# Ten selected tables instead of eleven, a three-part bottom product and unused products in TensorE's waits, in a recommendation tower

### What does this kernel compute?

```
e = stack([tbl_i[ids[:, i]] for i in range(26)], axis=1)     # 512 x 26 x 128
all_emb = concatenate([bottom[:, None, :], e], axis=1)       # 512 x 27 x 128
gram = einsum('bfd,bgd->bfg', all_emb, all_emb)
z = gram[:, triu_i, triu_j]                                  # 351 pairs
h = concatenate([z, bottom], axis=1)                         # 512 x 479
h = maximum(h @ W_top1 + b_top1, 0)                          # 512 wide
h = maximum(h @ W_top2 + b_top2, 0)                          # 256 wide
y = h @ W_top3
```

### What does the change do?

Of the eleven tables of 1000 rows only the last ten are selected; the first joins the gathered ones, which makes 16 gathers for each block, 64 in all. The bottom vector and its weights are split into high and low fp32r parts, and `base` becomes three fp32r products instead of one fp32 product; the low part is made by VectorE in a new step, `low`. A new step, `spin`, issues products whose result nothing reads, 22 in all. The turns of the third and fourth blocks and the Gram slices have other places in ORDER. The first row of ids is loaded into the buffer of the bottom weights instead of one of its own.

```diff
+HOT_MAX = 10
...
-    hot = [i for i, h in enumerate(heights) if h == HOT_ROWS]
+    hot = [i for i, h in enumerate(heights) if h == HOT_ROWS][-HOT_MAX:]
...
-    ("turn", 1, 2), ("hot", 7), ("turn", 1, 3), ("turn", 1, 4), ("hot", 8), ("turn", 2, 0), ("hot", 9),
-    ("turn", 2, 1), ("turn", 2, 2), ("hot", 10),
-
-    ("gram", 0, 0), ("gram", 0, 1), ("base", 0), ("gram", 0, 2), ("gram", 0, 3), ("turn", 2, 3), ("gram", 0, 4),
-    ("gram", 0, 5), ("turn", 2, 4), ("gram", 0, 6), ("gram", 0, 7), ("wrap", 0), ("gram", 1, 0), ("gram", 1, 1),
-    ("gram", 1, 2), ("gram", 1, 3),
-
-    ("pairs", 0), ("gram", 1, 4), ("gram", 1, 5), ("layer1", 0, 0), ("gram", 1, 6), ("layer1", 0, 1),
-    ("layer1", 0, 2), ("gram", 1, 7), ("layer1", 0, 3), ("gram", 2, 0), ("gram", 2, 1), ("hidden", 0), ("wrap", 1),
-    ("turn", 3, 0), ("layer2", 0),
-
-    ("pairs", 1), ("base", 1), ("layer1", 1, 0), ("gram", 2, 2), ("layer1", 1, 1), ("gram", 2, 3),
-    ("layer1", 1, 2), ("gram", 2, 4), ("layer1", 1, 3), ("gram", 2, 5), ("gram", 2, 6), ("gram", 2, 7),
-    ("hidden", 1), ("wrap", 2), ("turn", 3, 1), ("layer2", 1),
-
-    ("pairs", 2), ("turn", 3, 2), ("base", 2), ("layer1", 2, 0), ("layer1", 2, 1), ("turn", 3, 3),
-    ("layer1", 2, 2), ("layer1", 2, 3), ("turn", 3, 4), ("hidden", 2), ("gram", 3, 0), ("gram", 3, 1),
-    ("layer2", 2),
-
-    ("gram", 3, 2), ("gram", 3, 3), ("base", 3), ("gram", 3, 4), ("gram", 3, 5), ("gram", 3, 6), ("gram", 3, 7),
-    ("wrap", 3), ("pairs", 3), ("layer1", 3, 0), ("layer1", 3, 1), ("layer1", 3, 2), ("layer1", 3, 3),
-    ("hidden", 3), ("layer2", 3),
+    ("turn", 1, 2), ("hot", 7), ("turn", 1, 3), ("hot", 8), ("turn", 1, 4), ("hot", 9),
+
+    ("spin", 0, "G", 3), ("gram", 0, 0), ("gram", 0, 1), ("turn", 2, 0), ("gram", 0, 2), ("gram", 0, 3), ("low", 0),
+    ("base", 0), ("gram", 0, 4), ("gram", 0, 5), ("turn", 2, 1), ("gram", 0, 6), ("gram", 0, 7), ("wrap", 0),
+    ("gram", 1, 0), ("spin", 0, "A", 2), ("gram", 1, 1), ("spin", 0, "A", 2),
+
+    ("pairs", 0), ("gram", 1, 2), ("turn", 2, 2), ("layer1", 0, 0), ("gram", 1, 3), ("layer1", 0, 1),
+    ("gram", 1, 4), ("layer1", 0, 2), ("gram", 1, 5), ("layer1", 0, 3), ("gram", 1, 6), ("hidden", 0),
+    ("gram", 1, 7), ("layer2", 0), ("wrap", 1), ("turn", 2, 3), ("turn", 2, 4),
+
+    ("pairs", 1), ("base", 1), ("layer1", 1, 0), ("gram", 2, 0), ("gram", 2, 1), ("layer1", 1, 1), ("gram", 2, 2),
+    ("gram", 2, 3), ("layer1", 1, 2), ("gram", 2, 4), ("layer1", 1, 3), ("gram", 2, 5), ("gram", 2, 6),
+    ("hidden", 1), ("gram", 2, 7), ("layer2", 1), ("wrap", 2), ("turn", 3, 0),
+
+    ("pairs", 2), ("turn", 3, 1), ("low", 3), ("base", 2), ("layer1", 2, 0), ("layer1", 2, 1), ("layer1", 2, 2),
+    ("layer1", 2, 3), ("turn", 3, 2), ("hidden", 2), ("spin", 3, "G", 1), ("layer2", 2), ("turn", 3, 3),
+    ("turn", 3, 4), ("spin", 3, "G", 3),
+
+    ("gram", 3, 0), ("gram", 3, 1), ("gram", 3, 2), ("gram", 3, 3), ("base", 3), ("gram", 3, 4), ("gram", 3, 5),
+    ("gram", 3, 6), ("gram", 3, 7), ("wrap", 3), ("spin", 3, "A", 7), ("pairs", 3), ("spin", 3, "G", 2),
+    ("layer1", 3, 0), ("layer1", 3, 1), ("layer1", 3, 2), ("layer1", 3, 3), ("spin", 3, "G", 2), ("hidden", 3),
+    ("layer2", 3),
...
+            def spin(bank, count):
+                for _ in range(count):
+                    nc.tensor.matmul(bank, w1_hi[0:KP, 0, 0:P], w1_hi[0:KP, 0, :], start=True, stop=True)
...
+                elif name == "spin":
+                    pe.wait_ge(w1_hi_ok, 1)
+                    if step[2] == "A":
+                        if s >= 1:
+                            pe.wait_ge(h1_lo_ok, HALVES * s)
+                        spin(psA[:], step[3])
+                    else:
+                        if s >= 1:
+                            pe.wait_ge(gram_out, s)
+                        spin(psG[:, 0, :], step[3])
...
-                        pe.wait_ge(wb_in, 16)
+                        pe.wait_ge(wb_hi_ok, 1)
+                        pe.wait_ge(wb_lo_ok, 1)
...
-                    nc.tensor.matmul(psB[:], bot_t[:, s, :], wb[:], start=True, stop=False)
+                    pe.wait_ge(bot_lo_ok, 1 + (s == T - 1))
+                    nc.tensor.matmul(psB[:], bot_hi[:, s, :], wb_hi[:], start=True, stop=False)
+                    nc.tensor.matmul(psB[:], bot_hi[:, s, :], wb_lo[:], start=False, stop=False)
+                    nc.tensor.matmul(psB[:], bot_lo[:, s, :], wb_hi[:], start=False, stop=False)
...
+                        act.wait_ge(wb_in, 16)
+                        nc.scalar.activation(wb_hi[:], wb[:], ACT.Copy).then_inc(wb_hi_ok, 1)
...
+            def low(t0, t1):
+                dve.wait_ge(emptied, NTH["turn", t1 - 1, 0] + 1)
+                src = emb[:, t0:t1, 0:P * F].rearrange("p t (b f r) -> p f t b r", f=F, r=R)[:, 0]
+                nc.vector.tensor_tensor(bot_lo[:, t0:t1].rearrange("p t (b r) -> p t b r", r=R), src,
+                                        bot_hi[:, t0:t1].rearrange("p t (b r) -> p t b r", r=R).bitcast(F32),
+                                        ALU.subtract).then_inc(bot_lo_ok, 1)
...
+                    dve.wait_ge(wb_hi_ok, 1)
+                    nc.vector.tensor_tensor(wb_lo[:], wb[:], wb_hi[:].bitcast(F32), ALU.subtract).then_inc(wb_lo_ok, 1)
...
+                elif name == "low":
+                    low(s, T - 1 if s == 0 else T)
```

More of the change, by code:

```diff
@@ L149, in dlrm @@
         ident = sb("ident", [P, P])
-        bot_t = sb("bot_t", [P, T, P])
+        bot_hi = sb("bot_hi", [P, T, P], F32R)
+        bot_lo = sb("bot_lo", [P, T, P], F32R)
+        wb_hi = sb("wb_hi", [P, N1], F32R)
+        wb_lo = sb("wb_lo", [P, N1], F32R)
         emb = sb("emb", [P, T, SPAN])
@@ L155, in dlrm @@
         spread = sb("spread", [P, IDS, B], I32)
-        first_ids = sb("first_ids", [1, B], I32)
         first_row = sb("first_row", [1, B], F32R)
@@ L218, in dlrm @@
         wb_in = sem("wb_in")
+        wb_hi_ok = sem("wb_hi_ok")
+        wb_lo_ok = sem("wb_lo_ok")
+        bot_lo_ok = sem("bot_lo_ok")
         b2_clear = sem("b2_clear")
@@ L288, in load_ids @@
                              ids_hot[k:k + 1, :].to_broadcast((P, B))).then_inc(spread_in[k % IDS], 16)
-            sp.dma_start(first_ids[:], ids_hot[0:1, :]).then_inc(first_in, 16)
+            sp.dma_start(wb[0:1, :].bitcast(I32), ids_hot[0:1, :]).then_inc(first_in, 16)
             sp.dma_start(idx[:], ids.rearrange("p (t f) -> p t f", f=TABLES)).then_inc(ids_in, 16)
@@ L305, in _ @@
                                  w2.rearrange("(c k) n -> k c n", k=P)).then_inc(w2_in, 16)
+                    sp.wait_ge(first_ok, 1)
                     sp.dma_start(wb[:], w_bottom).then_inc(wb_in, 16)
@@ L343, in _ @@
         def _(pe):
+            def spin(bank, count):
+                for _ in range(count):
+                    nc.tensor.matmul(bank, w1_hi[0:KP, 0, 0:P], w1_hi[0:KP, 0, :], start=True, stop=True)
             pe.wait_ge(ones_ok, 1)
             pe.wait_ge(first_ok, 1)
-            nc.tensor.matmul(psA[:], ones_row[:], first_row[:], start=True, stop=True)
+            nc.tensor.matmul(psA[:], ones_row[:], first_row[:], start=True, stop=True).then_inc(first_ps, 1)
             nc.tensor.matmul(psG[:, 0, :], ones_row[:], first_row[:], start=True, stop=True).then_inc(first_ps, 1)
@@ L478, in columns @@
                 if k == 0:
-                    act.wait_ge(first_ps, 1)
+                    act.wait_ge(first_ps, 2)
                     src = psG[:, 0, :]
@@ L529, in _ @@
                     if step[2] == 0:
-                        nc.scalar.activation(bot_t[:, s, :], fill(n)[:, 0:P], ACT.Copy)
+                        nc.scalar.activation(bot_hi[:, s, :], fill(n)[:, 0:P], ACT.Copy)
                     dst = emb[:, s, 0:P * F].rearrange("p (b f r) -> p f b r", f=F, r=R)
@@ L604, in _ @@
             dve.wait_ge(first_in, 16)
-            nc.vector.tensor_copy(first_row[:], first_ids[:]).then_inc(first_ok, 1)
+            nc.vector.tensor_copy(first_row[:], wb[0:1, :].bitcast(I32)).then_inc(first_ok, 1)
             columns(0)
```

### What does the profiler show before the change?

One profiled execution on the slowest core, in us unless ns is written; L12 is line 12 of the kernel. 1 busy time (PEld: TensorE's weight loads), 2 busy tenths in 40 slices (PEclk: granted clock), 3 DMA queues, 4 the chain that ended last, 5 costly groups with the idle time before them and its releaser, 6 DMA issues.

```text
span 119.1 us, 3235 instructions
## 1 busy us (share of the span) xinstructions
PE 97.7 (82%) x1391; PEld 73.4 (62%) x1391; DVE 73.3 (62%) x97; ACT 60.6 (51%) x107; POOL 59.6 (50%) x68
## 2 busy tenths in 40 slices
PE   0349999389999999999689556999999989439891
PEld 0138686178878878676556455677678766427480
DVE  6599999998899999999875051136036121141022
ACT  4247979554998997996680221055037350040210
POOL 2777767777777777777776777760000000000000
PEclk9999999959999999999999999999999999975559
DMA  2999999999967778311211211211000000000000
GB/s 39 211 284 357 337 195 296 265 354 327 337 198 243 179 273 211 128 47 44 72 44 44 70 51 50 66 50 28 0 6 0 0 6 6 0 6 0 0 0 1
DMA packets 8113, 14.36 MB, mean 120 GB/s; under 512 B 1668, under 2 KB 3970, under 8 KB 8099
## 3 DMA queue, kind: packets, MB, share of 16 engines
q1 hardware_dynamic: 6179, 10.22, 28.6%
q0 software_dynamic: 1920, 3.94, 12.0%
HBM read 14.14 MB, written 0.00 MB: 119 GB/s over the span
## 4 chain that ended last, share of the span: by engine, by line
PE 42%; POOL 33%; issue 15%; DMA 4%; ACT 2%; DVE 2%; SPq 0%; ACTq 0%
POOL rows L337 33%; PE psX L397 6%; PE psG L397 5%; PE psB L430 4%; PE psB L408 3%; PE psB L435 3%; PE psX L367 3%; PE psB L431 3%; PE psB L455 3%; PE psA L443 3%; DMA rows<-tbl,idx 2%; PE psF L379 2%; PE psB L456 2%; PE psB L460 2%; DMA idx<-ids 2%
## 5 line engine op out<-in xcount | busy, mean ns | idle before, releaser
L337 POOL DMA_INDIRECT rows<-tbl,idx x60 | 58.8, 979 | 19.6 <-issue 17.7
L584 DVE TENSOR_TENSOR onehot<-spread,psB 128x2048 fp32r<-128x2048 int32 (+2 forms) x20 | 36.8, 1881 | 0.8 <-PE psX L367 0.8
L367 PE MATMUL psF<-onehot,hot_hi 128*128 128x512 f32 (+1 forms) x40 | 12.1, 449 | 2.5 <-ACT hot_hi L474 2.5
L569 DVE TENSOR_TENSOR hot_lo<-raw,hot_hi 128x512 fp32r<-128x512 f32 x22 | 14.2, 685 | 0.0
L367 PE MATMUL psX<-onehot,hot_hi 128*128 128x512 f32 (+1 forms) x48 | 13.9, 434 | 0.0
L474 ACT ACTIVATE hot_hi<-raw 128x1024 fp32r<-128x1024 f32 x11 | 11.7, 1060 | 2.2 <-DMA raw<-tbl 2.2
L367 PE MATMUL psX<-onehot,hot_lo 128*128 128x512 f32 (+1 forms) x48 | 12.2, 396 | 0.0
L367 PEld LDWEIGHTS psF<-onehot,hot_hi 128*128 128x128 f32 (+1 forms) x40 | 7.9, 213 | 5.3 <-issue 3.2
L533 ACT ACTIVATE emb<-psF 128x512 f32<-128x512 f32 (+2 forms) x14 | 7.2, 525 | 7.7 <-PE psF L379 7.7
L367 PEld LDWEIGHTS psX<-onehot,hot_hi 128*128 128x128 f32 (+1 forms) x48 | 9.4, 208 | 2.5 <-DVE onehot L584 0.3
L659 DVE TENSOR_TENSOR h_lo<-psA,h_hi 128x256 fp32r<-128x256 f32 x8 | 3.0, 420 | 12.7 <-ACT h_hi L560 12.7
(11 more groups left out here) (82 smaller groups left out, 127.5 us busy)
## 6 DMA issues: line engine op xcount, KB each, us to landing
raw<-tbl SPq DMA_DIRECT2D x11, 448.0 KB
spread<-ids_hot SPq DMA_DIRECT2D x10, 256.0 KB, 5.1
rows<-tbl,idx POOLq DMA_INDIRECT x60, 4.3
w_raw<-w_pairs SPq DMA_DIRECT2D x1, 702.0 KB
raw<-tbl SPq DMA_DIRECT2D x11, 52.0 KB
w_raw<-w_top SPq DMA_DIRECT2D x1, 512.0 KB, 9.4
bot<-bottom SPq DMA_DIRECT2D x1, 256.0 KB, 6.6
wb<-w_bottom SPq DMA_DIRECT2D x1, 256.0 KB, 9.9
```

What stands on the lines that cost most here:

```text
L337: nc.gpsimd.indirect_dma_start(rows[:, s % 2, f - 1, :], None, tables[table], bass.IndirectOffsetOnAxis(idx[:, s, table:table + 1], 0)).th ...
L367: last = nc.tensor.matmul(fill(n), part[0:kr, k % SPLIT, b, :], onehot[0:kr, k % 2, b, :], start=(b == 0 and part is hot_hi), stop=(b == S ...
L569: nc.vector.tensor_tensor(hot_lo[:, k % SPLIT, b0:b1], raw[:, k % RAW, b0:b1], hot_hi[:, k % SPLIT, b0:b1].bitcast(F32), ALU.subtract).the ...
L584: nc.vector.tensor_tensor(onehot[:, k % 2, lo:hi, :], bass.AP(src.tensor, src.offset, [list(src.ap[0]), [0, hi - lo], [1, B]]), bass.AP(ro ...
```

### How long did it take before?

| | before |
|---|---|
| median of 3 runs | 122.15 us |
| profiled execution, its own time | 120.95 us |
| its span in the profile | 119.1 us |
| mean granted TensorE clock | 0.943 |
| TensorE, VectorE, ScalarE, GpSimd busy | 97.7, 73.3, 60.6, 59.6 us |
| chain that ended last | TensorE 42%, GpSimd 33%, issue 15% of the span |

### What did the forecast say?

VectorE's masks were taken to set the pace until about 43 us, then TensorE. 122.15 - 5.8 (table) + 2.1 (turns, transposes) - 4.1 (clock) = 114.35, plus 0.9 overrun: 115.2 us, range 112.5 to 118.6.

### Did it help?

New time over old: 0.9361, so faster.

| | before | after |
|---|---|---|
| median of 10 runs each | 121.98 us | 113.69 us |
| lowest, highest | 120.47, 124.09 us | 113.13, 115.35 us |
| ratio, 95% interval | | 0.9361 [0.9309, 0.9414] |
| profiled execution, its own time | 120.95 us | 114.06 us |
| its span | 119.1 us | 112.3 us |

The kernel is 6.4% faster.

A forecast was written before the change was run, and what follows sets the result against it.

The forecast's parts named there:

- The dropped table: Selection stage: with one table fewer selected, Gram work can start about 5.8 us earlier, after the tenth selection.
- The moved turns as a pure cost: Busy middle: third block's turns, three times 0.6 us, plus 0.3 us for extra transposes, give back 2.1 us.
- 0.9 us for unused products that overrun: Allowance added to the summed time for unused products that last longer than the waits they fill: 0.9 us.
- The bottom product: Base product: three fp32r products (0.86 us) replace two passes (1.03 us), so it costs nothing.
- The clock at the end: Last 13.4 us: unused products in the wait keep the clock up; 9.77 us of TensorE work shrinks 42%, 4.1 us.
- The gathers: GpSimd: four more gathers at 1.25 us push the last rows to about 88 us, before their turn near 92 us.
- The sum: Whole kernel: 122.15 - 5.8 + 2.1 - 4.1 = 114.35 us, plus 0.9 us of overrun, gives 115.2 us.
- a falling clock: End of the kernel: if the clock falls despite the unused products, the time is 118 to 119 us.
- Its way to a slower kernel: Clock falls and all 22 unused products, about 0.22 us each, lie on the path, adding 4.8 us: 123.3 us.
- the pace of the selections: Kernel before, ahead of 43 us: VectorE's one-hot masks set one selected table every 4.7 us.
- almost without a gap from 43 us on: Kernel before: TensorE works almost without a gap from about 43 us to the end.

The follow-up runs named there:

- two variants of the new kernel with the same order of tables and turns: Kernel after without the eleven unused products of the last block (median 119.68 us), and without the eleven ahead of the last block's Gram work (114.66 us).

### Why was the prediction right, and which of its steps were off?

The forecast was 115.2 us, in a range of 112.5 to 118.6 us; 113.69 us was measured, 0.9361 of the time before [0.9309, 0.9414]. The direction and the two causes were right. The main cause of the outcome is the earlier start of the Gram work, 7.0 us in the two profiled executions (62.69 us before, 55.67 us after), by the dropped table together with the moved turns; the clock at the end, behind the last Gram product, adds 3.6 us, and 3.8 us are given back in the middle, from the first to the last Gram product (7.0 - 3.8 + 3.6 = 6.8 us, the spans' difference). The 7.0 us belong to this pair of executions: two variants of the new kernel with the same order of tables and turns started the Gram work at 57.69 and 57.88 us, behind waits of over 3 us for rows, and the kernel before with unused products added only behind its Gram work started it at 65.99 us, so that other pairs of traces give 4.8 to 10.3 us.

**The dropped table, forecast 5.8 us.** The size was near, the reason half right. With the eleventh selection put back into the new kernel, the Gram work started 5.06 us later, one period of VectorE's masks, and the time rose to 117.23 us, by 3.5 us. But the forecast took it that the Gram work could follow as soon as the tenth selection was done. With the turns of the third block put back in their old places, and still ten selected tables, TensorE stood 4.62 us waiting for gathered rows in the profiled execution, ran on at a granted clock of 0.50 and began the Gram work at 64.84 us; the kernel took 121.05 us (lowest 118.75). Since TensorE works through its list in order, those turns made the Gram work of the first block wait for rows of the third. The remaining 2 us of the earlier start are there with eleven tables as well (60.73 us against 62.69 us). By the traces, 1.2 us are VectorE's last masks, which began earlier: the first masks by 0.4 us, and no 0.76 us for VectorE behind a fourth selection at the lower clock. The other 0.75 us are the turns out of the way, with the 1.09 us wait for rows that one of them had. That the fourth selection ran at the upper clock is luck of this execution: in the two variants named above the same wait ahead of it was longer and its products slower.

**The moved turns as a pure cost, forecast 2.1 us, with 0.9 us for unused products that overrun.** This is the step that failed in kind: the turns' move was booked only as work added to the middle, while it is what lets the dropped table count. As a cost it was near: the middle grew by 3.78 us against 3.0 us forecast. TensorE was busy 4.07 us longer in it (39.95 us against 35.88 us). Some of that is the unused products: without the eleven ahead of the last block's Gram work, the stretch from the first Gram product to the end took 55.3 us instead of 56.6 us, in one execution.

**The bottom product, forecast to cost nothing.** Right for its work: in the chain that ended last, the fp32 product of the third block took 0.87 us and the three fp32r products 0.69 us (three times 0.23). Missed was a new wait: in the first block TensorE stood 0.89 us until VectorE had made the low part. The forecast called the fp32 product two passes, after the two records that the profile shows of it. "FP8 and Floating Point Precision" of the Trainium skill, section "TensorE Precision Notes", says that a true fp32 product is four passes through the array; the trace is near that, since four times 0.23 us is 0.92 us and 0.87 us was measured.

**The clock at the end, forecast 4.1 us.** The mechanism is shown from both sides. Without the eleven unused products of the last block the stretch behind the last Gram product took 15.12 us at a granted clock of 0.66; in the kernel before with just these added it took 11.57 us at 1.00; the kernels before and after took 15.22 and 11.66 us. In every execution the mean granted clock is lower without these products (0.929 to 0.970 in the new kernel, 0.914 to 0.958 in the old) than with them (0.984 to 1.0, and 0.971 to 0.986). The size was 0.5 us too large, though TensorE's own work shrank even by 4.3 us: from 9.80 us to 5.50 us, which is its 8.67 us in that stretch less 3.17 us of unused products. What was left out is the rest of the stretch, in which TensorE waits for copies by ScalarE and VectorE or does unused products: it grew from 5.42 us to 6.16 us. "TensorE: Matmul & The Clock Gate" of the Trainium skill, section "HAM oscillation — how this bites in real kernels", tells how waits between bursts of products bring the clock down; the trace agrees in kind, at the end (0.66 behind a wait, 1.00 with the wait filled) and in the selection stage (0.50 behind a wait of 2.26 us), where the wait was shorter than those the page tells of.

**The gathers, forecast to cause no wait with sixteen a block.** Right in the new order: the last was issued at 85.84 us, and no turn behind the start of the Gram work waited for rows. With the turns in their old places it would have been wrong, by the 4.62 us above.

**The sum.** It stood at 6.95 us of gain; the two profiled spans differ by 6.80 us and the medians by 8.29 us. That the sum met the spans so closely is partly luck: the earlier start was worth 1.2 us more than forecast, the middle cost 0.8 us more and the end gave 0.5 us less. The profiled execution of the kernel before, on whose rows the sum stands, was 1.0 us below its median, and the one after 0.4 us above its own. What made other executions of the kernel before longer is not shown. A candidate is the wait for rows ahead of its last selection: 1.09 us in its trace, 3.67 us in the trace of the same kernel with unused products at its end, which took 122.04 us.

**Prices and readings that were off.** By the forecast's own terms a falling clock gives 118.5 us, or 119.3 us with the overrun, where it says 118 to 119. Its way to a slower kernel lets the clock fall but prices the unused products at the upper clock's pace; at a granted clock of 0.50 three of them took 1.63 us, with the turns back in their old places. Neither bears on the outcome, since the clock at the end held. Two readings of the kernel before were loose as well: the pace of the selections is 4.8 us a table in VectorE's timeline, not 4.7 us, and TensorE does not work almost without a gap from 43 us on, since between 62.7 and 72.6 us it is busy for 6.32 of 9.90 us.

Open is what the table is worth with the old order and nothing else changed: 118.66 us against 122.7 us by medians, 118.11 against 119.0 us by the lowest times.

### What carries over to other kernels?

Before crediting a removed piece of work on an in-order engine, look at what the engine meets next in its list: a step that waits for slow transfers, and that the next stage does not need, can take the gain back until it is moved behind that stage. A wait that TensorE cannot avoid, ahead of a serial tail, can be filled with products that nothing reads; count them so that they end when the wait ends (here at 102.48 us; VectorE's pairs were done at 102.45 us and ScalarE's at 102.59 us). And a wait's price is not only its length: look at the granted clock behind it.

### What did the runs show of the hardware that was not expected?

- The granted clock fell behind waits for gathered rows in the middle of dense work, not only at the end: to 0.50 between 24 and 27 us in the kernel before, behind 2.26 us without TensorE work. In six of the eight traces, eight products of 128x512 behind waits of 2.14 to 3.67 us took 3.23 to 3.66 us instead of 2.09 us. Behind 1.79 us in the kernel after the clock stayed at 1.00.
- The same wait differs from one execution and variant to another: for the third turn of the first block it ran from 1.31 to 3.45 us in the eight traces (2.26 us before, 1.79 us after the change).
- Among the Gram products TensorE stops for 0.5 to 2.5 us at places where the profile shows nothing that it waits for (1.08, 0.95 and 1.19 us after the change, 1.49, 2.08 and 1.17 us before). Without the early unused products one of these stops, of 1.61 us, stood behind the last Gram product. No run tried their cause, but the traces hold a strong hint: the profile has a DMA queue of kind "instruction" with 11 packets of 16 KB, and in all eight traces each stop of 0.5 us or more ends 2.2 to 2.9 us after such a packet starts (after the change packets start at 60.41, 94.43 and 97.90 us, and the stops end at 62.98, 96.77 and 100.32 us). So TensorE seems to wait for its own next instructions where it works through many short products; that is argued, not shown.
